# Moving the mask bias from VectorE to ScalarE, and the place where ScalarE's feed-forward loop turns

### What is the reference?

```python
scores = jnp.einsum('bhqd,bhkd->bhqk', q, k) / jnp.sqrt(jnp.float32(D_K))
scores = jnp.where(mask == 0, jnp.float32(-1000000000.0), scores)
attn = jax.nn.softmax(scores, axis=-1)
...
x = x + _L0_xattn_ref(_layernorm(x, axis=-1), ctx_1024, ctx_1024, mask, ...)
...
y = jax.nn.silu(hf @ w1 + fc1_bias)
z = y @ w2 + fc2_bias
return residual + 0.5 * z.reshape(residual.shape)
```

### What was edited?

ScalarE makes the bias with two instructions, abs and then relu(-1e30 * mask + 1e30), in place; that is +1e30 where the mask is 0, and VectorE subtracts it from the scores where it added -1e30 before. ScalarE does this two sequences ahead, in step 1, where VectorE did it one sequence ahead, in step 0. The mask is loaded earlier in each sequence. In the feed-forward layer ScalarE's loop turns between blocks 6 and 7 of the odd sequence, and begin stands in its own block everywhere; the other engines' loops stay.

```diff
         def body(b, par):            # on_sync
             load_res(b - 1, 0)
             load_x(b + 2)
+            load_mask(b + 2, par)
...
-            load_mask(b + 2, par)
...
     def on_scalar(act):
+        def make_bias(b, par):
+
+            if exists(b):
+                act.wait_ge(mask_in[par], by_parity(b, par) * 8 + 16)
+                wait(act, masked, b * KT - KT)
+                nc.scalar.activation(bias[:, par, :, :], mask_sb[:, par, :, :], ACT.Abs).then_inc(bias_begun, 1)
+                act.wait_ge(bias_begun, b + 1)
+                nc.scalar.activation(bias[:, par, :, :], bias[:, par, :, :], ACT.Relu, scale=MASKED,
+                                     bias=masked_col[:, 0:1]).then_inc(bias_done, 1)
...
+            make_bias(0, 0)
+            make_bias(1, 1)
...
                 else:
                     a_his(b, par, g - 1)
+                if g == 1:
+                    make_bias(b + 2, par)
...
     def on_vector(dve):
-        def make_bias(b, par):
-
-            if exists(b):
-                dve.wait_ge(mask_in[par], by_parity(b, par) * 8 + 16)
-                nc.vector.tensor_scalar(bias[:, par, :, :], mask_sb[:, par, :, :], 0.0, MASKED,
-                                        ALU.is_equal, ALU.mult).then_inc(bias_done, 1)
...
                     bias[:, par, :, :].unsqueeze(2).to_broadcast([P, TT, HG, KEYS]),
-                    ALU.add).then_inc(masked, 1)
+                    ALU.subtract).then_inc(masked, 1)
...
-            make_bias(0, 0)
...
                 if g == 0:
                     project(b - 2, 3)
-                    make_bias(b + 1, 1 - par)
...
     # feed-forward, on_scalar
+    TURN = 7
...
-            begin(0, 0)
-
-        def body(b, par):
-            for f in range(NF):
-                if f:
-                    begin(b, f)
+
+        def blocks(b, par, fs):
+            for f in fs:
+                begin(b, f)
...
-            if exists(b + 1):
-                begin(b + 1, 0)
...
-        run(act, start, body, end)
+        early, late = range(TURN), range(TURN, NF)
+        start()
+        blocks(0, 0, early)
+        blocks(0, 0, late)
+        blocks(1, 1, early)
+        with act.Fori(1, BATCH // 2) as pair:
+            blocks(pair * 2 - 1, 1, late)
+            blocks(pair * 2, 0, early)
+            blocks(pair * 2, 0, late)
+            blocks(pair * 2 + 1, 1, early)
+        blocks(LAST, 1, late)
+        end()
```

More of the change, by code:

```diff
@@ L480, in attention @@
     minus_zero = sb("minus_zero", [P, 1])
+    masked_col = sb("masked_col", [P, 1])
     mask_sb = sb("mask_sb", [P, 2, TT, KEYS], I32)
@@ L497, in attention @@
     x2_out = [sem(f"x2_out{t}") for t in range(TT)]
-    bias_done, res_ready = sem("bias_done"), sem("res_ready")
+    bias_begun, bias_done, res_ready = sem("bias_begun"), sem("bias_done"), sem("res_ready")
     work_full, work_free = sem("work_full"), sem("work_free")
@@ L693, in start @@
             nc.gpsimd.memset(minus_zero[:, :], -ZERO_POINT).then_inc(zero_set, 1)
+            nc.gpsimd.memset(masked_col[:, :], -MASKED).then_inc(zero_set, 1)
             head.finish_ln(pool, 1)
@@ L792, in start @@
             act.wait_ge(bq_done, 1)
-            act.wait_ge(zero_set, 1)
+            act.wait_ge(zero_set, 2)
+            make_bias(0, 0)
+            make_bias(1, 1)
             for g in range(3):
```

### What did one profiled run look like?

The page is one execution under the profiler, slowest core; times in us unless marked ns, Lnnn a source line. Parts: engine busy times, 40 slices in busy tenths (PEclk is TensorE's granted clock), DMA queues, the critical chain, the costliest instruction groups (busy, mean ns, idle before and its releaser), DMA issues.

```text
span 1991.6 us, 34066 instructions
## 1 busy us (share of the span) xinstructions
PE 1876.8 (94%) x9081; PEld 1541.2 (77%) x9081; DVE 1617.9 (81%) x2359; ACT 1425.1 (72%) x2952; POOL 1206.3 (61%) x1019
## 2 busy tenths in 40 slices
PE   7779998989898989989999999999999999999998
PEld 7667787778787868877788878878878788788876
DVE  5478887878787878866889888988888888888887
ACT  5277676667575757656787778777877787778775
POOL 2034443434343434446797779777977788788776
PEclk9889999999999999989999999999999999999999
DMA  7423343333333334238301100110011011101100
GB/s 272 146 55 97 113 118 107 112 112 112 111 114 107 116 109 112 87 129 321 114 14 43 43 23 21 43 43 19 24 43 43 1 43 43 43 0 42 43 22 22
DMA packets 140351, 158.48 MB, mean 80 GB/s; under 512 B 72929, under 2 KB 85473, under 8 KB 138161
## 3 DMA queue, kind: packets, MB, share of 16 engines
q1 hardware_dynamic: 140208, 157.07, 25.0%
HBM read 96.61 MB, written 60.42 MB: 79 GB/s over the span
## 4 chain that ended last, share of the span: by engine, by line
PE 72%; DVE 11%; issue 6%; ACT 6%; POOL 1%; ACTq 0%; DVEq 0%; POOLq 0%
PE score L1672 11%; PE score L1675 10%; PE work L1049 8%; PE work L1687 8%; PE work L1004 6%; PE work L1085 6%; PE tbank L1702 5%; PE tbank L1705 5%; PE work L1705 3%; PE tbank L1071 3%; PE work L1702 3%; DVE y L1576 2%; ACT prob L756 2%; DVE total L901 2%; DVE pT L866 2%
## 5 line engine op out<-in xcount | busy, mean ns | idle before, releaser
L1576 DVE SCALAR_TENSOR_TENSOR y<-score,s_col,y 128x512 f32<-128x512 f32 x768 | 575.6, 750 | 136.3 <-ACT y L1490 95.7
L1443 POOL TENSOR_TENSOR z_sum<-z_sum,z_part 128x512 f32<-128x512 f32 x320 | 411.3, 1300 | 46.3 <-ACT z_part L1507 44.5
L1431 POOL TENSOR_TENSOR a<-y,a 128x512 fp32r<-128x512 f32 x256 | 331.6, 1295 | 170.6 <-ACT y L1499 152.9
L1672 PE MATMUL score<-hT,w 128*128 128x512 f32 x1024 | 404.6, 395 | 2.5 <-issue 0.5
L1675 PE MATMUL score<-hT,w 128*128 128x512 f32 x1024 | 399.5, 390 | 0.0
L645 POOL TENSOR_TENSOR prob<-prob,inv 128x1232 f32<-128x1232 f32 x64 | 144.1, 2251 | 392.4 <-DVE inv L903 392.4
L1507 ACT ACTIVATE z_part<-tbank,s_col 128x512 f32<-128x512 f32 x320 | 209.8, 687 | 117.1 <-PE tbank L1705 108.5
L756 ACT ACTIVATE prob<-prob,neg_peak 128x77 f32<-128x77 f32 x1024 | 275.0, 356 | 2.2 <-DVE neg_peak L895 2.2
L1672 PEld LDWEIGHTS score<-hT,w 128*128 128x128 f32 x1024 | 192.1, 188 | 64.8 <-DVE y L1576 14.7
L1687 PE MATMUL work<-a,w 128*128 128x512 f32 x768 | 218.9, 393 | 5.0 <-POOL a L1431 4.9
L1675 PEld LDWEIGHTS score<-hT,w 128*128 128x128 f32 x1024 | 192.3, 188 | 37.4
(11 more groups left out here) (113 smaller groups left out, 3386.9 us busy)
## 6 DMA issues: line engine op xcount, KB each, us to landing
x_sb<-in_x SPq DMA_DIRECT2D x16, 1024.0 KB, 6.3
res<-in_x SPq DMA_DIRECT2D x64, 256.0 KB, 3.4
w_kept_dram<-made SPq DMA_DIRECT2D x16, 1024.0 KB, 5.1
x_kept_dram<-res SPq DMA_DIRECT2D x64, 256.0 KB, 2.0
x<-x_kept_dram SPq DMA_DIRECT2D x16, 1024.0 KB, 5.2
out_x<-x SPq DMA_DIRECT2D x64, 256.0 KB, 2.4
w<-w_kept_dram SPq DMA_DIRECT2D x16, 576.0 KB, 11.7
codes<-in_fc_q SPq DMA_DIRECT2D x32, 256.0 KB, 5.4
```

Of the source, the lines that this page charges most:

```text
L1431: nc.gpsimd.tensor_tensor(a[:, f % 2, LO, :], y[:, f % 2, :], a[:, f % 2, HI, :].bitcast(F32), ALU.subtract).then_inc(a_lo, 1)
L1443: nc.gpsimd.tensor_tensor(z_sum[:, c + 1, :], z_sum[:, c + 1, :], z_part[part_of(f, c)][:, :], ALU.add).then_inc(z_added, 1)
L1576: nc.vector.scalar_tensor_tensor(out=y[:, f % 2, :], in0=g_bank[:, k, :], scalar=s1_col[:, k, f:f + 1], in1=y[:, f % 2, :], op0=ALU.mult, ...
L1672: nc.tensor.matmul(g_bank[:, k, :], w[f][:, hi], hT[par][:, HI, k, :], start=True, stop=False)
```

### How long did it take before?

| | before |
|---|---|
| time, median of 3 (range) | 1989.01 us (1988.42 to 1989.2) |
| profiled execution, time / span | 1993.69 us / 1991.6 us |
| PE, DVE, ACT, POOL busy over the span | 94%, 81%, 72%, 61% |
| attention, 500 to 700 us: PE, DVE, ACT, POOL busy | 181.0, 157.1, 132.2, 83.2 us of 200 |
| feed-forward, 920 to 1980 us: PE, DVE, ACT, POOL busy | 1052.2, 926.0, 838.1, 846.5 us of 1060 |
| make_bias on VectorE (L847) | 16 times, median 1.93 us |

### What was predicted before the run?

Attention was taken as bound by a loop through TensorE, ScalarE and VectorE, the feed-forward layer by busy TensorE; 1989 us less 7.5 (attention) and 2 (feed-forward) gave about 1979.5, forecast as 1980 us, range 1968 to 1991.

### What happened to the run time?

Faster: a run takes 1.3% less time than it did.

The changed kernel takes 1962.57 us, median of 4 runs (1960.95 to 1965.06), beside 1988.72 us before; the ratio is 0.987, with a 95% interval of 0.9853 to 0.9887. That is 26 us faster, about three times the gain forecast.

A forecast was written before the change was run, and what follows sets the result against it.

The forecast's parts named there:

- The forecast for step 0: Attention, step 0: without the bias VectorE's subtraction of the low part starts about 0.8 us earlier, not 2, limited by ScalarE's copies.
- For step 1: Attention, step 1: two ScalarE passes, 0.42 us each, about 0.95 with the wait, start VectorE's subtraction some 0.25 us later.
- Net 0.5 us a sequence: Attention: the gain per sequence forecast from the earlier start in step 0 and the later start in step 1.
- The total of 7.5 us: Attention: the net gain of 0.5 us a sequence taken over 15 sequences, about 7.5 us.
- 1989 - 7.5 - 2: Whole kernel: time before, less 7.5 us gained in attention and 2 us in the feed-forward layer, about 1979.5 us.
- The feed-forward term: Feed-forward layer: moving ScalarE's turn gains 2 us, as the new place's delay of a block's start has some slack.
- The six waits: Feed-forward layer: TensorE waits for GpSimd's low part six times, 4.9 us together, taken to be as many as the loop turns.
- The way to slower: Attention: ScalarE's 0.95 us passes in full into the loop, 13 us, about 2002 us; chance of over 0.2% slower 0.13.

### Why was the prediction wrong?

The direction was right, the size was not: 1980 us was forecast, in a range of 1968 to 1991, and 1962.57 measured.

**The main cause of the measured gain is the place of ScalarE's attention loop in its program, not the work that was moved.** Before, ScalarE stood still after each of five turns of that loop for about 5 and 3 us, 40.6 us together, with nothing to release it, and TensorE with it, for 4.90 us at the turn looked at; after the change these gaps are gone. With the prologue padded by waits that wait for nothing, 10 instructions in all, and no work moved, the kernel took 1954.0 us beside 1991.0, without gaps; with 128 instructions of the same padding it took 1994.4, with 40.3 us of gaps again. That the gaps are fetches of code is read from the code queue of the traces: in each of the ten gaps a packet of code starts 1.7 to 2.2 us before ScalarE goes on, and between 290 and 790 us there are 24 or 25 such packets in the three kernels with gaps and none in the four without. The Trainium skill ("Runtime: NRT & Kernel Launch", section "Instruction fetch mechanics") states that code is fetched ahead in sequence only, and that a taken branch to a target outside the blocks held forces a fetch before execution goes on; the trace agrees, with 5.26 us between the last instruction ahead of the jump and the first behind it. The packets of this queue have 8192 bytes, and a shift by 128 instructions restored the gaps. The Trainium skill ("Runtime: NRT & Kernel Launch", section "Instruction fetch mechanics") puts a block at 16 KiB, 256 instructions, so by its figures 8192 bytes are 128 instructions (an estimate). That gaps return half such a block on fits the smaller unit, but with three places tried it is not shown; nor is it shown why the loop holds without a fetch at 328 and not at 318.

**The bias, step by step, was sized well.** The forecast for step 0 was that VectorE's subtraction starts 0.8 us earlier, and not 2, because ScalarE becomes the next limit: it was 0.83, and VectorE then waited 0.73 us for ScalarE. For step 1 it was 0.25 us later, from two passes of 0.42 us: it was 0.20, and they took 0.45 and 0.56. Net 0.5 us a sequence was forecast; the pitch fell from 47.2 to 46.8 us. The total of 7.5 us was too high: the first three sequences lost 2 us, and between two kernels with ScalarE's loop in the same place the bias's move brought 4.0 us up to the end of attention. Over the whole program nothing of it is left: the old kernel with 10 instructions of padding took 1954.0 us, the bias part of the change alone 1954.5.

**The step that failed is the sum itself, "1989 - 7.5 - 2": it had no term for the attention loop's turns.** The edit was taken to act where its work stands. But it adds 10 instructions ahead of ScalarE's attention loop, and the profile before showed a pitch of 55.3 us at a turn beside 47.2 elsewhere: 8 us, five times, in reach of any edit that moves the code. These turns are 40 us of the 43.3 by which attention shortened.

**The feed-forward term had the wrong sign.** A gain of 2 us was forecast, from GpSimd's low part being waited for at the turns, with slack for a late start of a block in the new place. The six waits were misread as one for each turn: five stand behind the turns, 3.2 us together, and the sixth, 1.7 us, at the very end of the kernel, at 1981.2 us. The first half happened all the same: the five went, and the sixth stayed. But the layer took 14.8 us longer. Moving the turn alone cost it 2.7 us (1061.9 to 1064.6): of each pair of sequences the one behind the old place gained 1.2 us, and the one with the new place, where ScalarE starts block 7 up to 1.5 us late, lost 1.3; and ScalarE's loop now jumps back six times where it did five, so this makes about 2 of the 2.7 us. The bias part alone cost the layer 5.3 us: the instructions it removed from VectorE shifted VectorE's loop from instruction 842 to 834, and VectorE's idle time ahead of its first sum after a turn grew from 1.80 to 4.06 us in the changed kernel (4.28 with the bias alone). It also moved ScalarE's loop in that layer, from 1048 to 1065, and no run tells the two apart. Putting the loop back to 842 by 16 empty waits in the changed kernel brought it from 1962.6 to 1951.8 us. The rest of the loss is that the gaps no longer coincide. A pair of sequences took 134.4 us before; with VectorE's long gap 135.5 while ScalarE turned at the same place, and 137.1 once ScalarE turned elsewhere: there ScalarE's turn still cost 1.3 us, and the sequence behind VectorE's gap of 4 us was no shorter for it (69.3 us beside 68.9). That two gaps side by side cost about the longer of them, and apart cost both, is a reading of these times.

**The way to slower did not come.** It was that the time ScalarE needs for the bias in step 1 passes in full into attention's loop of copy, subtraction and transposition, and makes the kernel 13 us slower. ScalarE's 1 us there reached VectorE as 0.20 us only, and the sequence's pitch fell.

### What carries over to other kernels?

Before an edit is credited or blamed, compare the pitch of a loop's passes with and without a turn, and look for idle time that nothing released right behind the jump: in this kernel it was 40 us of attention, and 10 instructions of padding removed it. An edit that adds or removes a few instructions ahead of a loop moves that loop's code on its engine, so test it against the old kernel padded to the same place. Where turns of several engines cost time, moving one of them apart from the others may add its gap to theirs rather than hide it.

### What did the runs show that was not expected?

ScalarE's attention loop of 276 instructions turned without a fetch when it began at instruction 328, and was followed by about five packets of 8192 bytes in every pass when it began at 318 or 446. The second gap fell one activation after the first (5.26 and 2.98 us), as if the first fetch had brought only the end of a block; that reading is argued. VectorE's feed-forward loop of 444 instructions is sensitive in the same way: 8 instructions earlier, and its idle time ahead of the first sum grew by about 2.2 us at each turn. The loss of TensorE at these turns is larger than its listed waits show: in the feed-forward layer they add to 7.6 us before and 10.4 in the changed kernel, while the layer took 14.8 us longer. The same 4799 matmuls count as 1054.3 us of busy time before and 1064.6 after, at a mean granted clock of 1.00 in both: right behind the turn at 1137.81 us matmuls start 0.34 and 0.45 us apart that start 0.23 apart elsewhere, and the profile does not list the time between them as a wait. In attention TensorE's granted clock fell to 0.5 at the turns where ScalarE stood still, for about 24 us over five turns; no kernel without the gaps shows that between 290 and 790 us.
